# A graph kernel: gate biases by one VectorE addition, a last chunk of eight tiles, late turns over two queues

### Which function is being tuned?

```python
w = relu(edgefeats @ fnet_w1 + fnet_b1) @ fnet_w2 + fnet_b2
W = w.reshape(-1, nc, nc)
for _ in range(2):
    xj = hx[edge_src]
    m = einsum('ei,eio->eo', xj, W)
    agg = segment_sum(m, edge_dst, num_segments=n_nodes) * inv_deg[:, None]
    gi = agg @ w_ih.T + b_ih
    gh = hx @ w_hh.T + b_hh
    r = sigmoid(i_r + h_r); z = sigmoid(i_z + h_z)
    n = tanh(i_n + r * h_n)
    hx = (1.0 - z) * n + z * hx
```

### What does the change do?

The hidden gates lose their four products of a two-row bias with ones. Instead VectorE adds a bias row to gate_h once per pass, after the last step; the row is b_hh, with b_ih added in its first 32 columns. The 25 groups are laid out over the banks in other pieces, and a clearing of part of sum_bank moves from both passes to the second convolution. The last chunk works on its 8 real tiles instead of 14: three picked tiles instead of nine. The reading of the last three window positions moves ahead, into the last step. Of the five late turns, three stay on SyncE's queue and two go to ScalarE's. In the first pass, SyncE issues the early turns ahead of the two key loads of the next pass instead of behind them.

```diff
+REAL = -(-EDGES // P)
+LAST = REAL - (CHUNKS - 1) * CH
+SHARED = 23
@@
-        HIDDEN_GATES = [(1, 0), (0, 0), (3, 0), (3, GROUP * GATES)]
+        HIDDEN_GATES = [(1, 0, 0, 8), (3, 0, 8, 16), (0, 0, 16, 23), (3, GROUP * GATES, 23, 24), (3, GROUP * GATES + GATES, 24, NT)]
@@
+        def turn_nodes(eng, t0, t1, done):
+            for t in range(t0, t1):
+                at = t % GROUP * FEAT
+                eng.dma_start(turned[at:at + FEAT, t // GROUP * P:(t // GROUP + 1) * P], acc[:, t * P:(t + 1) * P]).then_inc(done, 16)
@@
+        def tiles_of(c):
+            return LAST if not within(c, 1) else CH
@@ SyncE
                         steps(sp, step)
+                        sp.wait_ge(added, EARLY_CHUNKS + g * CHUNKS)
+                        turn_nodes(sp, 0, EARLY, early_turned)
                         if g == 0:
                             for c in range(2):
                                 sp.wait_ge(key_far_made, CHUNKS - 2 + c + 1)
                                 load_keys(1, c, c)
-                        sp.wait_ge(added, EARLY_CHUNKS + g * CHUNKS)
-                        turn_nodes(g, 0, EARLY, early_turned)
...
                     sp.wait_ge(node_free, g + 1)
-                    turn_nodes(g, EARLY, NT, late_turned)
+                    turn_nodes(sp, EARLY, SHARED, late_turned)
@@ ScalarE
-                w = (CH - POOL_T[r]) * P
+                w = (tiles_of(c) - POOL_T[r]) * P
...
-                for (b, c0), (t0, t1) in zip(HIDDEN_GATES, GROUPS):
+                for b, c0, t0, t1 in HIDDEN_GATES[0:3] + [(3, GROUP * GATES, 23, NT)]:
...
                 if ph >= GRU1:
+                    act.wait_ge(node_free, g + 1)
+                    turn_nodes(act, SHARED, NT, late_turned)
@@ VectorE
-                mine = CH - POOL_T[r]
+                mine = tiles_of(c) - POOL_T[r]
...
-                nc.vector.tensor_reduce(xsrc[r][:, POOL_T[r]:CH, :], picked[:, 0:mine, :, :], AX.X, ALU.add).then_inc(xsrc_ready, 1)
+                nc.vector.tensor_reduce(xsrc[r][:, POOL_T[r]:tiles_of(c), :], picked[:, 0:mine, :, :], AX.X, ALU.add).then_inc(xsrc_ready, 1)
...
+                m = tiles_of(c)
                 nc.vector.tensor_tensor(
-                    xwin[s].rearrange("p (j n i) -> p j n i", n=WIN, i=FEAT),
+                    xwin[s][:, 0:m * WIN * FEAT].rearrange("p (j n i) -> p j n i", n=WIN, i=FEAT),
...
                             widen(g, c, s, r, n)
+                            if not within(c, 1):
+                                firsts.extend(window_first(k) for k in range(CHUNKS - 3, CHUNKS))
...
+                        steps(dve, step)
                         dve.wait_ge(gates_kept, g + 1)
-                        nc.vector.memset(sum_bank[:, TW:TW + SLOTS], 0.0)
-                        steps(dve, step)
+                        nc.vector.tensor_tensor(gate_h, gate_h, over_nodes(state_bias[:, :], NT), ALU.add)
                         make_place(g, CHUNKS - 1, 1)
-                        firsts = [window_first(c) for c in range(CHUNKS - 3, CHUNKS)]
@@ TensorE
-                for k, (t0, t1) in enumerate(GROUPS):
-                    n, w = (t1 - t0) * FEAT, (t1 - t0) * GATES
-                    b, c0 = HIDDEN_GATES[k]
-                    mm(bank[b][:, c0:c0 + w], ones[0:2, :], gate_bias[:, 0:w], start=True, stop=False)
-                    last = mm(bank[b][:, c0:c0 + w], turned[0:n, k * P:(k + 1) * P], whh_blocks[0:n, 0:w], start=False, stop=True)
+                for b, c0, t0, t1 in HIDDEN_GATES:
+                    k = t0 // GROUP
+                    n, at = (GROUPS[k][1] - GROUPS[k][0]) * FEAT, (t0 - k * GROUP) * GATES
+                    last = mm(bank[b][:, c0:c0 + (t1 - t0) * GATES], turned[0:n, k * P:(k + 1) * P], whh_blocks[0:n, at:at + (t1 - t0) * GATES],
+                              start=True, stop=True)
...
-                for j in range(CH - POOL_T[r]):
+                for j in range(tiles_of(c) - POOL_T[r]):
...
-                for j in range(CH):
+                for j in range(tiles_of(c)):
...
-                for j in range(0, CH, 2):
+                for j in range(0, tiles_of(c), 2):
```

More of the change, by code:

```diff
@@ L19 @@
 CHUNKS = TILES // CH
+LAST = REAL - (CHUNKS - 1) * CH
+assert 0 < LAST <= CH and LAST % 2 == 0
 LS = NT + 1
@@ L49 @@
 EARLY_CHUNKS = CHUNKS - 5
+SHARED = 23
 HALVES = ((0, 2 * GROUP), (2 * GROUP, NT))
 def gnn_kernel(nc, x_in, xg_in, src_in, src_flat, dst_in, first_in, edge_t, w1_in, b1_in, gw1_in, gb1_in, gw2_in, gb2_in,
-               w2_in, b2_in, w2_pair, b2_pair, fold_in, wih_in, whh_in, bih_in, gate_bias_in, ident_in, iota_in, wide_in, twice_h, twice_l, slot_in, keys_in, out):
+               w2_in, b2_in, w2_pair, b2_pair, fold_in, wih_in, whh_in, bih_in, bhh_in, ident_in, iota_in, wide_in, twice_h, twice_l, slot_in, keys_in, out):
     f32, i32, bf16, f16 = mybir.dt.float32, mybir.dt.int32, mybir.dt.bfloat16, mybir.dt.float16
@@ L129, in gnn_kernel @@
         gcn_parts = rings[:, at:at + 3 * NT * FEAT // 2].bitcast(bf16).rearrange("p (t k f) -> p t k f", k=3, f=FEAT)
-        gate_bias = rings[0:2, at:at + GROUP * GATES]
         assert max(at + 3 * NT * FEAT // 2, 2 * (HOT_H + HOT_L)) <= 5 * ALL + GROUP * FEAT + P
@@ L150, in gnn_kernel @@
         bih = sb("bih", [P, GATES])
+        state_bias = sb("state_bias", [P, GATES])
         w2q = sb("w2q", [P, FEAT // 2, HIDDEN])
@@ L279, in gnn_kernel @@
         out_stored = sem("out_stored")
-        N_CONSTS = 17
+        N_CONSTS = 18
         SORTED = "the general path is taken unless the nodes of every sub-chunk lie in order and within its columns"
@@ L286, in gnn_kernel @@
         GCN_BANKS = [(0, 0, GROUP), (1, GROUP, 2 * GROUP), (2, 2 * GROUP, NT)]
-        HIDDEN_GATES = [(1, 0), (0, 0), (3, 0), (3, GROUP * GATES)]
+        HIDDEN_GATES = [(1, 0, 0, 8), (3, 0, 8, 16), (0, 0, 16, 23), (3, GROUP * GATES, 23, 24), (3, GROUP * GATES + GATES, 24, NT)]
+        assert 7 * GATES <= TW
         def steps(eng, step):
@@ L305, in steps_of_two, with pair_count @@
                 step(c, c % 2, c // 2 + 1)
+        def turn_nodes(eng, t0, t1, done):
+            for t in range(t0, t1):
+                at = t % GROUP * FEAT
+                eng.dma_start(turned[at:at + FEAT, t // GROUP * P:(t // GROUP + 1) * P], acc[:, t * P:(t + 1) * P]).then_inc(done, 16)
         def pairs_until(g, c):
             return c * PAIRS + g * (CHUNKS * PAIRS)
-        def pair_count(r, j):
-            own = (CH - POOL_T[r] + 1) // 2
+        def tiles_of(c):
+            return LAST if not within(c, 1) else CH
+        def pair_count(c, r, j):
+            own = (tiles_of(c) - POOL_T[r] + 1) // 2
             return 1 if j // 2 < own - 1 else 1 + PAIRS - own
@@ L331, in _ @@
             loads += [(gb[0][:, :], gb1_in.to_broadcast([P, FEAT])), (gb[1][:, :], gb2_in.to_broadcast([P, FEAT])),
-                      (bih[:, :], bih_in.to_broadcast([P, GATES]))]
+                      (bih[:, :], bih_in.to_broadcast([P, GATES])), (state_bias[:, :], bhh_in.to_broadcast([P, GATES]))]
             assert len(loads) == N_CONSTS + 1
@@ L373, in load_hidden @@
                 sp.dma_start(hidden_ring[r], hidden_dram[:, ds(c * CW, CW)]).then_inc(hidden_in[r], 16)
[L375 to L378, removed]
             for k in range(GCN1, GRU2 + 1):
@@ L389, in _ @@
                     sp.nop()
-                    sp.dma_start(gate_bias, gate_bias_in).then_inc(whh_in_place, 16)
                 sp.wait_ge(table_ready, k)
@@ L768, in pick_low @@
                     dve.wait_ge(pick_done, pairs_until(g, c) + (j // 2 + 1))
-                    low = low_hot[:, ds(c * PE_MAX + (PE_MAX - mine + j), m), 0:LOWS]
+                    low = low_hot[:, ds(c * PE_MAX + (PE_MAX - CH + POOL_T[r] + j), m), 0:LOWS]
                     nc.vector.tensor_tensor(
@@ L772, in pick_low @@
                         low.rearrange("p j (o b) -> p j o b", o=1).to_broadcast([P, m, FEAT, LOWS]), ALU.mult
-                    ).then_inc(picked_low, pair_count(r, j))
+                    ).then_inc(picked_low, pair_count(c, r, j))
                 dve.wait_ge(picked_low, pairs_until(g, c) + PAIRS)
-                nc.vector.tensor_reduce(xsrc[r][:, POOL_T[r]:CH, :], picked[:, 0:mine, :, :], AX.X, ALU.add).then_inc(xsrc_ready, 1)
+                nc.vector.tensor_reduce(xsrc[r][:, POOL_T[r]:tiles_of(c), :], picked[:, 0:mine, :, :], AX.X, ALU.add).then_inc(xsrc_ready, 1)
             def split(of, to, left, link):
@@ L798, in widen @@
                     dve.wait_ge(summed, c + (g * CHUNKS - 1))
+                m = tiles_of(c)
                 nc.vector.tensor_tensor(
-                    xwin[s].rearrange("p (j n i) -> p j n i", n=WIN, i=FEAT),
-                    xsrc[r].rearrange("p j (o i) -> p j o i", o=1).to_broadcast([P, CH, WIN, FEAT]),
-                    window_shows.rearrange("p (j n o) -> p j n o", n=WIN, o=1).to_broadcast([P, CH, WIN, FEAT]),
+                    xwin[s][:, 0:m * WIN * FEAT].rearrange("p (j n i) -> p j n i", n=WIN, i=FEAT),
```

(25 more changed lines are left out.)

### What did one profiled run look like?

One profiled execution on the slowest core, in us unless ns is written; L12 is line 12 of the kernel. 1 busy time (PEld: TensorE's weight loads), 2 busy tenths in 40 slices (PEclk: granted clock), 3 DMA queues, 4 the chain that ended last, 5 costly groups with the idle time before them and its releaser, 6 DMA issues.

```text
span 1144.5 us, 53132 instructions
## 1 busy us (share of the span) xinstructions
PE 1004.2 (88%) x19950; PEld 893.6 (78%) x19951; DVE 1016.0 (89%) x1709; ACT 836.8 (73%) x1352; POOL 576.8 (50%) x614
## 2 busy tenths in 40 slices
PE   2788887867799999999999995799999999999992
PEld 1556655657689999999999984599999999999981
DVE  8898999974779999999999995699999999999994
ACT  0666767740378888888888885289888888888861
POOL 0000000000277777777777770477777777777750
PEclk9998999988899999999999997699999999999996
DMA  2222222221323333333333321233233333333320
GB/s 69 74 87 87 92 91 87 87 83 46 94 64 83 87 88 80 88 88 79 92 84 79 92 66 37 57 83 99 80 81 94 80 79 94 81 83 92 79 39 11
DMA packets 75036, 89.74 MB, mean 78 GB/s; under 512 B 17835, under 2 KB 59477, under 8 KB 74965
## 3 DMA queue, kind: packets, MB, share of 16 engines
q1 hardware_dynamic: 55444, 83.73, 24.5%
q0 software_dynamic: 19520, 5.04, 5.5%
HBM read 73.68 MB, written 14.60 MB: 77 GB/s over the span
## 4 chain that ended last, share of the span: by engine, by line
PE 67%; ACT 11%; DVE 8%; issue 7%; ACTq 2%; SPq 2%; DMA 2%; DVEq 0%
PE psum L1148 45%; ACT arena L482 9%; PE psum L1166 7%; PE psum L1182 4%; PE psum L1196 2%; SPq L378 2%; PE psum L1171 2%; PE psum L1205 1%; PE psum L1124 1%; PE psum L1186 1%; DVE rings L714 1%; ACTq L475 1%; PE psum L1083 1%; ACT arena L526 1%; DMA turned<-arena 1%
## 5 line engine op out<-in xcount | busy, mean ns | idle before, releaser
L455 POOL DMA_INDIRECT arena<-table_dram,gidx x610 | 576.6, 945 | 529.9 <-DMA table_dram<-rings 344.7
L1148 PE MATMUL psum<-fresh,arena 128*128 128x208 bf16 x6084 | 549.4, 251 | 7.3 <-ACT arena L541 2.9
L1148 PEld LDWEIGHTS psum<-fresh,arena 128*128 128x128 bf16 x6084 | 521.9, 99 | 22.7 <-issue 6.7
L770 DVE TENSOR_TENSOR arena<-psum,arena 128x416 f32<-128x416 f32 (+1 forms) x550 | 273.6, 550 | 22.6 <-PE psum L1148 20.4
L775 DVE TENSOR_REDUCE arena<-arena 128x128 f32<-128x1664 f32 (+1 forms) x116 | 237.4, 2047 | 4.0
L482 ACT ACTIVATE arena<-psum 128x416 f32 x272 | 146.7, 539 | 62.7 <-ACT arena L482 39.6
L799 DVE TENSOR_TENSOR arena<-arena,psum 128x1344 f32<-128x1344 f32 x116 | 180.3, 1555 | 12.2 <-ACT psum L500 9.1
L530 ACT ACTIVATE arena<-arena,ones 128x1024 bf16<-128x1024 f16 (+1 forms) x116 | 142.4, 1228 | 12.3
L526 ACT ACTIVATE arena<-arena,keys 128x1024 f16<-128x1024 f16 (+1 forms) x116 | 141.1, 1216 | 5.4 <-issue 5.3
L536 ACT ACTIVATE arena<-arena,ones 128x1024 bf16<-128x1024 f16 (+1 forms) x116 | 141.7, 1222 | 0.2
L531 ACT ACTIVATE arena<-arena,keys 128x1024 f16<-128x1024 f16 (+1 forms) x116 | 140.6, 1212 | 0.0
(11 more groups left out here) (164 smaller groups left out, 871.9 us busy)
## 6 DMA issues: line engine op xcount, KB each, us to landing
arena<-hidden_dram SPq DMA_DIRECT2D x116, 224.0 KB
arena<-keys_dram SPq DMA_DIRECT2D x86, 288.0 KB
hidden_dram<-fresh SPq DMA_DIRECT2D x68, 192.0 KB, 1.9
arena<-table_dram,gidx POOLq DMA_INDIRECT x610
arena<-keys_dram SPq DMA_DIRECT2D x30, 256.0 KB
edges_sb<-in_edge_t SPq DMA_DIRECT2D x68, 78.0 KB
table_dram<-rings SPq DMA_DIRECT2D x4, 200.0 KB, 1.9
turned<-arena SPq DMA_DIRECT2D x50, 8.0 KB, 1.8
```

Source lines behind the costliest of these rows:

```text
L455: pool.indirect_dma_start(out=xsrc[c % 4][:, j, :], out_offset=None, in_=rows[ph], in_offset=bass.IndirectOffsetOnAxis(ap=gidx[:, t:t + 1] ...
L770: nc.vector.tensor_tensor(picked[:, j:j + m, :, :], pick_bank[j // 2][:, 0:m * LOWS * FEAT].rearrange("p (j b f) -> p j f b", j=m, f=FEAT) ...
L1148: last = mm(pick_bank[j // 2][:, at:at + (t1 - t0) * FEAT], key_hot[s][:, a * EC + j * P:a * EC + (j + 1) * P], parts[:, k, t0:t1, :], sta ...
```

### How long did it take before?

| | |
|---|---|
| median of 3 runs | 1147.95 us (1146.13 to 1152.29) |
| the profiled execution, its own time | 1146.4 us |
| its span in the profile | 1144.5 us |
| PE busy | 1004.2 us (88%) |
| DVE busy | 1016.0 us (89%) |
| ACT busy | 836.8 us (73%) |
| POOL busy | 576.8 us (50%) |
| chain that ended last, by engine | PE 67%, ACT 11%, DVE 8%, issue 7%, SPq 2%, DMA 2% |

### What was expected?

TensorE work opening the passes and engine hand-offs in their tails were taken as the critical chain: -5.7 - 2.4 - 2.4 + 3.2 = -7.3 us, so 1141.0 us, between 1135.5 and 1147.0; faster 0.57, same 0.37, slower 0.06.

### What happened to the run time?

The edit hardly moved the run time (-0.41%).

The changed kernel took 1144.11 us (median of 16 runs, 1138.83 to 1149.03) against 1148.34 us before (16 runs, 1145.78 to 1152.29). The medians lie 4.2 us apart; the ratio of the two sets of runs is 0.9959, 95% interval 0.9944 to 0.9975, which is 4.7 us. The profiled execution's span fell from 1144.5 to 1140.1 us.

A forecast was written before the change was run, and what follows sets the result against it.

The forecast's parts named there:

- The two-row products are on the chain and cost 2.9 us per pass: Start of each pass: four two-row products in series with the products they prepare; removing them shortens both passes by 5.7 us.
- The gate addition fills a gap: VectorE's added bias addition, 1,200 elements, about 1.4 us, fills the gap in which VectorE waited anyway.
- The key loads behind the early turns hold ScalarE up: First pass's end: keys land near 699.5, ScalarE stands still over 9 us; part hidden behind TensorE's wait, 3.2 us lost.
- The short last chunk gives 2.4 us in the second pass: Last chunk: less picking, reduction and widening save some 3.4 us of VectorE's chain, 2.4 counted in the second pass.
- Two of five late turns on a second queue save 1.2 us per pass: End of both passes: moving two late turns to ScalarE's queue takes 1.2 us of 3.05 off each pass.

### Why the kernel became 0.4% faster, and which steps of the prediction held

The main cause: three parts of the change make the kernel 1.2 to 1.3% faster, and a fourth, the order in which SyncE issues two kinds of transfers at the end of the first pass, takes 0.9% back. With that order alone undone, the changed kernel took 1136.08 us, 0.9871 of the time before (0.9851 to 0.9891), where the whole change reached 0.9959 (0.9944 to 0.9975). The order alone, put into the kernel before, made it slower, 1.0075 (1.0061 to 1.0089). The other parts one by one: the bias change 0.9934 (0.9917 to 0.9951), the short last chunk 0.997 (0.9951 to 0.9989), the late turns 0.9979 (0.9962 to 0.9996). Their gains add up to 1.17% (0.66 + 0.30 + 0.21), close to the 1.29% of the three together.

The predicted 1141.0 us with 1135.5 to 1147.0 held the measured 1144.11, and the direction was right. The gain was forecast as 7.3 us and came out at 4.7, under half a per cent, where I had held more to be likelier. That the time still fell into the range owes something to misses that cancel: the new order of issue cost more than I had counted and the second pass's tail gave nothing, while the first pass's tail gave a gain that I hadn't counted, and the steps of both passes, at which I had put nothing, were 2.7 us shorter in these two traces, for a cause that stays open. Step by step:

- *The two-row products are on the chain and cost 2.9 us per pass.* It held, and was a little small: in the changed kernel the stretch up to the copy of the gates fell by 2.8 us (16.3 to 13.5) in the first pass and 3.3 (11.9 to 8.6) in the second, and with the bias change alone by 3.3 and 3.7. That part's ratio of 0.9934 is 7.6 us of 1149; the products account for 5.7 and these stretches for 7.0.
- *The gate addition fills a gap.* It held. It takes 1.40 us, as estimated, and with the bias change alone the tails were 25.6 and 24.9 us, against 27.4 and 24.4 before.
- *The key loads behind the early turns hold ScalarE up.* The mechanism was right: ScalarE waited 10.13 us, where I had said over 9. The size was not: I put the loss at 3.2 us, but the first pass's tail, from the addition of chunk 52 to the first late turn, grew by 5.8 (27.4 to 33.2), and against the same kernel with the key loads put back ahead of the early turns by 8.8 (24.4). The 5.8 is what is left of the 8.8 after the shorter chunk's gain in that tail. Two things were missed. The keys released ScalarE 4.08 us after their issue, where I had allowed about 2. And far less of the stall was hidden than I thought. I took it that TensorE would wait for the early turns anyway, as it did until 705.1 in the kernel before; but of that time it stood only 2.19 us for them, and with the turns issued first this wait was gone. The gate products in the first tail, in the kernel before and in that kernel with the order alone changed:

```profile
705.15 2.93 PE L1083 MATMUL psum<-rings,turned 128*128 128x384 f32 x4 [2.19 <-DMA turned<-arena]
718.09 2.19 PE L1083 MATMUL psum<-rings,turned 128*128 128x384 f32 x4
```

With the order alone changed, the addition of chunk 55 came 10.1 us later than before, counted from that of chunk 52, and the first late turn 7.4 us later: 2.7 us were hidden. Between the changed kernel and the one with the key loads put back ahead it was 10.8 and 8.8 us: 2.0 us hidden.
- *The short last chunk gives 2.4 us in the second pass.* This failed: that tail is 24.6 us after and 24.4 before. VectorE's reduction did fall from 2.10 to 0.80 us and its widening from 1.56 to 0.96. But in the changed kernel the widening waited 1.50 us for the last gather, not for ScalarE's window copies as I had it, and behind it TensorE's gate products waited for the early turns. The 20 of them go out one by one once chunk 52 is added, whatever the chunk's length; with the short chunk alone, TensorE stood idle for 2.85 us for them. In the changed kernel it stood for 0.86 us, and the products then took 2.93 us at half the granted clock instead of 1.56: together 2.2 us, about what the shorter chunk was to give. With the key loads put back ahead of the early turns, starting the turns two chunks sooner took that wait away, and the second tail fell from 26.4 to 23.0 us (the changed kernel's was 24.6). In the first pass, where I had counted nothing, the short chunk alone saved 3.4 us (27.4 to 24.0): the last keys are made sooner, and the early turns, which stood behind a key load that waits for them, started 1.9 us sooner; the other half is that the last of them landed faster, 1.75 us after its issue instead of 3.70, and no run shows why.
- *Two of five late turns on a second queue save 1.2 us per pass.* It held: alone they saved 1.3 and 1.2 us. In the changed kernel it was 0.7 and 1.6, as single issues now and then take twice their usual 0.59 us. The Trainium skill, page "DMA: Bandwidth & Descriptors", section "Issuing engines are not separate DMA queues", says that issuing from several engines saves only the time that the sequencer needs to start a transfer. The traces agree: 1.2 us is two issues.

Not settled: VectorE stood for about 2.7 us in front of the last but one addition of the second tail, with its input ready, before the change and after it. A wait of this kind, 2.7 us long, is there in every run; with the bias change alone it stood in front of the addition before that one, with the short chunk alone in front of the last. Nor do the runs say whether the first pass's steps are shorter for the bias change. A higher granted clock in the first step does not account for it: over the first 10 us from the first copy of the gates it was 0.83 in the kernel before and 1.00 in the changed one, but 1.00 too with the late turns alone and with the order alone, where these steps were the longer ones (368.2 and 368.1 us against 366.1).

### What carries over to other kernels?

A queue that issues one by one is a resource like an engine: 20 transfers of 0.6 us are a wall of 12 to 14 us, and what stands behind it should not be what another engine needs inside the next step. Before work is made shorter, look for what else ends at the same place: the shorter chunk ran into transfers whose start it did not move. And before a wait is counted as cover for another, look how long the engine really stands in it, and whether the change leaves it there: here TensorE's wait was 2.19 us, and the new order, which was to hide behind it, removed it.

### What did the runs show of the hardware?

The same transfers land at different times. The last of the 20 early turns released TensorE between 1.75 and 3.70 us after its issue, in the seven tails of five kernels in which TensorE waited for it, each time with the same 19 turns in front. The key load behind the 20 turns released ScalarE 4.08 us after its issue, and 3.94 with the order alone changed; whether its size (256 KB against 8 KB) or the turns in front made it so, no run separates.

TensorE's clock can double a short piece of the chain. The four gate products of the second tail took 1.56 us at a granted clock of 1.00 in the kernel before and 2.93 us at 0.50 in the changed one, behind waits of 2.27 and 0.86 us. The waits right in front don't tell the level: 1.32 and 1.34 us stood in front of the fast ones, and 1.41 and 1.34 us in front of products that took 2.93 us at 0.50, in the kernel with the late turns alone on two queues.
